# An attention block's start-up: a half store feeding the first head group, own places for batch 1's key and query pieces, and a new order of the value factors

**Trace summary.** One profiled execution on the slowest core, in us unless ns is written; L12 is line 12 of the kernel. 1 busy time (PEld: TensorE's weight loads), 2 busy tenths in 40 slices (PEclk: granted clock), 3 DMA queues, 4 the chain that ended last, 5 costly groups with the idle time before them and its releaser, 6 DMA issues. The chain is left out here.

```text
span 441.6 us, 6346 instructions
## 1 busy us (share of the span) xinstructions
PE 326.9 (74%) x2055; PEld 165.2 (37%) x2055; DVE 310.2 (70%) x868; ACT 195.3 (44%) x338; POOL 205.8 (47%) x274
## 2 busy tenths in 40 slices
PE   0846008659999999998879799969797998969201
PEld 0335006224444444453335344524353554424100
DVE  2665056984888787778897667876987878955353
ACT  0340040013757566575555365634553555568111
POOL 7353034664465567746443756472315424623221
PEclk9956557555999999999898689995988999989855
DMA  7278989270167574738926056498060700000000
GB/s 235 56 247 242 216 299 268 57 154 0 23 137 178 144 153 89 212 120 190 236 84 142 27 108 190 143 189 168 9 147 27 154 4 2 1 3 2 24 0 24
DMA packets 40035, 51.92 MB, mean 118 GB/s; under 512 B 5817, under 2 KB 33081, under 8 KB 39993
## 3 DMA queue, kind: packets, MB, share of 16 engines
q1 hardware_dynamic: 38050, 51.13, 46.7%
q10 hardware_dynamic: 1952, 0.40, 0.5%
HBM read 31.10 MB, written 19.92 MB: 116 GB/s over the span
## 5 line engine op out<-in xcount | busy, mean ns | idle before, releaser
L1107 DVE CUSTOM_DVE_ANT_0 sheet<-SB,sheet 128x512 f32<-128x512 f32 x256 | 169.9, 687 | 49.2 <-PE SB L454 29.9
L683 ACT ACTIVATE PT<-ST 128x512 f32<-128x512 f32 x248 | 143.4, 599 | 128.7 <-PE ST L494 86.8
L830 POOL TENSOR_TENSOR Rm<-sheet,mx 128x512 f32<-128x512 f32 x64 | 67.3, 1051 | 101.6 <-DVE mx L1107 70.4
L489 PE MATMUL ST<-id_sb,Rm 128*128 128x128 f32 x248 | 78.4, 316 | 10.4 <-DMA Qst<-mrows 8.2
L505 PE MATMUL CB<-PT,Vst 128*32 128x512 f32 x512 | 73.6, 649 | 0.4 <-ACT PT L683 0.4
L454 PE MATMUL SB<-Kst,Qst 96*128 96x256 bf16 (+1 forms) x192 | 65.7, 342 | 10.2 <-DVE mx L1107 9.9
L456 PE MATMUL SB<-Kst,Qst 96*128 96x256 bf16 (+1 forms) x192 | 64.8, 338 | 0.0
L491 PE MATMUL ST<-Qst,Kst 99*128 99x384 bf16 (+2 forms) x186 | 55.0, 296 | 0.0
L494 PE MATMUL ST<-Qst,Kst 99*128 99x128 bf16 (+2 forms) x186 | 52.2, 281 | 0.0
L489 PEld LDWEIGHTS ST<-id_sb,Rm 128*128 128x128 f32 x248 | 36.8, 148 | 38.4 <-ACT PT L683 17.5
L1097 DVE TENSOR_TENSOR sheet<-EB,fix_sb 128x512 f32<-128x512 f32 x64 | 44.0, 687 | 5.0
(11 more groups left out here) (158 smaller groups left out, 403.0 us busy)
## 6 DMA issues: line engine op xcount, KB each, us to landing
Kst<-stacks SPq DMA_DIRECT2D x32, 384.0 KB, 5.8
Qst<-stacks SPq DMA_DIRECT2D x32, 384.0 KB, 8.3
stacks<-parts SPq DMA_DIRECT2D x18, 384.0 KB, 3.3
stacks<-parts SPq DMA_DIRECT2D x18, 256.0 KB, 3.3
stacks<-parts SPq DMA_DIRECT2D x18, 128.0 KB, 3.1
stacks<-Rm SPq DMA_DIRECT2D x6, 384.0 KB, 3.3
stacks<-Rm SPq DMA_DIRECT2D x6, 256.0 KB, 3.4
Kst<-stacks SPq DMA_DIRECT2D x16, 96.0 KB, 8.6
```

Of the source, the lines that this page charges most:

```text
L489: s = mm(bank[:, tile], Rm[:, rm_slot(b, c, j), t, :], id_sb[:, :], start=True, stop=True, is_transpose=True)
L683: nc.scalar.activation(PT[:, t % 2, j, :], turned_bank(b, c, 4 * t + j)[:, :], ACT.Exp).then_inc(exp_ready, 1)
L830: nc.gpsimd.tensor_tensor(Rm[:, rm_slot(b, c, j), :, :], scored_diag[j % 2], m, ALU.subtract).then_inc(rm_ready, 1)
L1107: v.tensor_tensor_reduce(out=scored(j % 2, t), in0=score_bank(4 * j + t)[:, :], in1=window(t), scale=1.0, scalar=NEG, op0=ALU.add, op1=ALU ...
```

**Old kernel.**

| | before |
|---|---|
| median of 3 runs | 443.1 us (441.25 to 444.37) |
| the profiled execution, its own time | 443.36 us |
| its span in the trace | 441.6 us |
| granted TensorE clock, mean | 0.844 of full speed |
| PE busy | 326.9 us, 74% |
| DVE busy | 310.2 us, 70% |
| ACT busy | 195.3 us, 44% |
| POOL busy | 205.8 us, 47% |

**Reference program.**

```python
q, k, v = heads(x @ Wq.T + bq), heads(x @ Wk.T + bk), heads(x @ Wv.T + bv)
eq, ek  = heads(x @ Weq.T + beq), heads(x @ Wek.T + bek)
decay   = exp(-0.1 * abs(pos[:, None] - pos[None, :]))
attn    = softmax(q @ k.T * SCALE + 0.5 * (eq @ ek.T * SCALE * decay))
a, p    = sigmoid(x @ amp_w.T + amp_b), tanh(x @ ph_w.T + ph_b) * pi
sup     = v @ mix_w.T + mix_b                                   # per head
mixed   = v + 0.3*a*cos(p)*sup + 0.3*a*sin(p)*roll(sup, 1)
x = layernorm(x + layernorm(x + (attn @ mixed) @ Wo.T + bo))
x = layernorm(x + fp8_gemm(x))
```

**Patch.** The first group is loaded from a store of its own: of the four pieces of batch 0, only the slots that hold all three parts once are stored at first (`SLOTS`, stage 0), then `load_first` fills group 0's stacks from those slots with 15 smaller loads, and the other slots (stages 1 and 2) are stored behind it. Query parts are now kept in reversed order (`place`), so that a slot run is a plain slice. Batch 1's pieces go to places of their own (the unused face of `parts`, and the space of groups 2 and 3 in `Kst`, `key_parts`), so that they don't wait for a store of batch 0. On ScalarE, the value factors (`Exp`, `Tanh`, `Sin`) run before the parts of piece (1, 3), and a first small activation stands at the start. On TensorE, piece 2 of batch 0 is projected first and the amplitude and phase products run before two projections of batch 1. Piece 2 of batch 1 is split on VectorE behind the value chain's short steps. The loads' semaphores are split by kind, and the memsets of GpSimd wait for the weights. The diff, without its blank lines, the declarations of semaphores, the constants' loads and memsets, and lines that only change an index:

```diff
@@ -28,7 +28,7 @@
-KEY_SLOTS = ((0, 3), (3, 2), (5, 1))
+SLOTS = ((0, 3, (0, 0)), (3, 2, (1, 0)), (5, 1, (2, 0)))
...
@@ -256,6 +259,27 @@
+        def key_parts(g):
+            return both_faces(slice(0, P), g)[:, :, 0:3 * S].rearrange("p f (a n) -> p f a n", a=3)
+        def home(n):
+            return key_parts(3) if n == 5 else parts[:, n % 2, :, :, :]
+        def faces(b, k):
+            plain_face = 1 if b == 1 else 0
+            return slice(0, 2) if k >= 2 else slice(plain_face, plain_face + 1)
+        def place(k, i):
+            return i if k % 2 else 2 - i
+        def loaded(g, b):
+            return 16 * LOADS * (b + 1) + (16 * (FIRST_LOADS - LOADS) if g == 0 else 0)
...
@@ -321,40 +344,60 @@
-            def store(what, b, k, s):
+            def store(what, b, k, s, stages=(0, 1, 2)):
                 to = rows_of[b % 2, k % 2]
-                for f in range(1 if k < 2 else 2):
-                    for first, n in KEY_SLOTS:
-                        dst = to[2 if k < 2 else f, first:first + n].rearrange("t r h n -> (r h) t n")
-                        if k % 2 == 1:
-                            src = what[:, f, 0:n, :]
-                        else:
-                            src = what[:, f, 3 - n:4 - n, :].broadcast_to([P, n, S])
-                        sp.dma_start(dst, src).then_inc(s, 16)
+                for stage in stages:
+                    first, n, position = SLOTS[stage]
+                    at = position[k % 2]
+                    for f in range(faces(b, k).start, faces(b, k).stop):
+                        e = 2 if k < 2 else f if k % 2 else 1 - f
+                        dst = to[e, first:first + n].rearrange("t r h n -> (r h) t n")
+                        sp.dma_start(dst, what[:, f, at:at + n, :]).then_inc(s, 16)
             def store_parts(b, k):
                 n = piece(b, k)
                 hold(sp, parts_ready, n)
-                store(parts[:, n % 2, :, :, :], b, k, parts_stored[n % 2])
+                store(home(n), b, k, parts_stored[n % 2])
+            def load_first():
+                heads = slice(0, GH)
+                for side in (1, 0):
+                    for first, n, position in SLOTS:
+                        slots = slice(position[side], position[side] + n)
+                        for kind in range(2):
+                            rows = slice(KE * kind + HD * first, KE * kind + HD * (first + n))
+                            if side == 0:
+                                dst = Qst[rows, 0, :, :, :].rearrange("p f j n -> p f (j n)")
+                            else:
+                                dst = both_faces(rows, 0)
+                            if kind == 0:
+                                src = rows_of[0, side, 0:2, slots, :, heads, :].rearrange("f t r h n -> (t r) f (h n)")
+                            else:
+                                src = rows_of[0, side, 2, slots, :, heads, :].rearrange("t r h n -> (t r) (h n)")
+                                src = src.unsqueeze(1).broadcast_to([HD * n, 2, GH * S])
+                            sp.dma_start(dst, src).then_inc(stacks_in[0], 16)
+                        if side == 1:
+                            sp.dma_start(stack(rows, 0)[:, PLAIN_AT:FACE].rearrange("p (h n) -> p h n", h=GH),
+                                         rows_of[0, 1, 2, slots, :, heads, P:S - P].rearrange("t r h n -> (t r) h n"))\
+                                .then_inc(stacks_in[0], 16)
...
@@ -373,22 +416,30 @@
+            def copy_ones(g):
+                sp.dma_start(stack(slice(KR, KR + MP), g), stack(slice(KR, KR + MP), 0)).then_inc(ones_set[g], 16)
             sp.wait_ge(const_set, 6)
-            for g in range(1, NG):
-                sp.dma_start(stack(slice(KR, KR + MP), g), stack(slice(KR, KR + MP), 0)).then_inc(ones_set, 16)
-            store_parts(0, 0)
-            store_parts(0, 1)
-            sp.wait_ge(early_split, 5)
-            store(parts_early[0], 0, 2, early_stored[0])
-            sp.wait_ge(early_split, 10)
-            store(parts_early[1], 0, 3, early_stored[1])
-            load_stacks(0)
+            copy_ones(1)
+            first_pieces = ((0, parts_ready, 1, home(1), parts_stored[1]), (1, parts_ready, 2, home(2), parts_stored[0]),
+                            (2, early_split, 5, parts_early[0], early_stored[0]),
+                            (3, early_split, 10, parts_early[1], early_stored[1]))
+            for k, split_done, value, what, s in first_pieces:
+                sp.wait_ge(split_done, value)
+                store(what, 0, k, s, (0,))
+            for k, _, _, _, s in first_pieces:
+                sp.wait_ge(s, 16 if k < 2 else 32)
+            load_first()
+            for k, _, _, what, s in first_pieces:
+                store(what, 0, k, s, (1, 2))
             load_stacks(1)
             store_parts(1, 0)
             store_parts(1, 1)
             sp.wait_ge(early_split, 15)
-            store(parts_early[0], 1, 2, early_stored[0])
+            store(key_parts(2), 1, 2, early_stored[0])
             store_parts(1, 3)
+            sp.wait_ge(early_stored[0], 192)
+            copy_ones(2)
...
@@ -551,28 +605,31 @@
-            pe.wait_ge(in_first, 16 * NFIRST)
-            pe.wait_ge(scaled, 7)
+            pe.wait_ge(in_weights, 16 * NWEIGHTS)
+            pe.wait_ge(scaled, 5)
+            project(0, 2, None, 0, EB, early_ready)
+            pe.wait_ge(in_bias, 16 * NBIAS)
             mm(SB[2][:, 0:4], order_sb, braw_sb, start=True, stop=True).then_inc(bias_turned, 1)
-            for k in (0, 2, 1, 3):
-                project(0, k, None, 0, (MB, SB[0], EB, SB[1])[k], early_ready if k > 1 else proj_ready)
+            project(0, 0, None, 0, MB)
+            project(0, 3, None, 0, SB[1], early_ready)
+            project(0, 1, None, 0, SB[0])
             pe.wait_ge(in_rest, 16 * NREST)
             pe.wait_ge(bias_set, 4)
             project(1, 2, early_split, 1, EB, early_ready)
             mm(SB[2][:, 0:P], fix_sb[:, 0, :], id_sb[:, :], start=True, stop=True, is_transpose=True).then_inc(fix_turned, 1)
             mm(ST[0][:, 0:D], wvn_sb[:, :], mix_sb[:, :], start=True, stop=True)
+            pe.wait_ge(vprep, 1)
+            mm(ST[0][:, D:2 * D], bvb_sb[:, :], mix_sb[:, :], start=True, stop=True).then_inc(vp_ready, 1)
             pe.wait_ge(proj_copied, 1)
             project(1, 0, hi_ready, 1)
-            pe.wait_ge(proj_copied, 2)
-            project(1, 1, hi_ready, 2, SB[0])
-            project(1, 3, early_split, 6, SB[1])
-            pe.wait_ge(vprep, 1)
-            mm(ST[0][:, D:2 * D], bvb_sb[:, :], mix_sb[:, :], start=True, stop=True).then_inc(vp_ready, 1)
             for i in range(B * NT):
                 m = mm(ST[1][:, i * 2 * H:(i + 1) * 2 * H], hsT_sb[:, i * P:i * P + P], wap_sb[:, :],
                        start=True, stop=True)
             m.then_inc(vp_ready, 1)
+            pe.wait_ge(proj_copied, 2)
+            project(1, 1, hi_ready, 2, SB[0])
+            project(1, 3, early_split, 6, SB[1])
...
@@ -657,18 +714,20 @@
-                hold(act, parts_stored[n % 2], stored(n - 2))
+                if b >= 2:
+                    hold(act, parts_stored[n % 2], stored(n - 2))
+                to = home(n)[:, faces(b, k), place(k, 0), :]
                 if k < 2:
-                    nc.scalar.activation(parts[:, n % 2, 0, 0, :], bank[:, :], ACT.Identity, bias=bqk_sb[:, k:k + 1]).then_inc(hi_ready, 1)
+                    nc.scalar.activation(to[:, 0, :], bank[:, :], ACT.Identity, bias=bqk_sb[:, k:k + 1]).then_inc(hi_ready, 1)
                 else:
                     hold(act, faced_ready, n)
-                    nc.scalar.activation(parts[:, n % 2, :, 0, :], faced, ACT.Copy).then_inc(hi_ready, 1)
+                    nc.scalar.activation(to, faced, ACT.Copy).then_inc(hi_ready, 1)
             def cast_mid(b, k):
                 n = piece(b, k)
                 hold(act, left_ready, n)
-                f = slice(0, 1 if k < 2 else 2)
-                nc.scalar.activation(parts[:, n % 2, f, 1, :], faced[:, f, :], ACT.Copy).then_inc(mid_ready, 1)
+                left = faced[:, 0:1 if k < 2 else 2, :]
+                nc.scalar.activation(home(n)[:, faces(b, k), place(k, 1), :], left, ACT.Copy).then_inc(mid_ready, 1)
...
@@ -724,20 +785,21 @@
-            cast_hi(1, 3)
             act.wait_ge(in_rest, 16 * NREST)
             act.wait_ge(vprep, 4)
             co = lambda i: co_sb[:, i, :].rearrange("p (i h) -> p i h", h=H)
             nc.scalar.activation(co(0), ap_sb[:, :, 0:H], ACT.Exp, scale=-1.0).then_inc(vact, 1)
             nc.scalar.activation(co(1), ap_sb[:, :, H:2 * H], ACT.Tanh).then_inc(vact, 1)
-            act.wait_ge(vact, 2)
+            act.wait_ge(vact, 3)
             nc.scalar.activation(co_sb[:, 2, :], co_sb[:, 1, :], ACT.Sin, scale=math.pi).then_inc(vact, 1)
-            cast_mid(1, 3)
             act.wait_ge(const_set, 2)
             act.wait_ge(vprep, 5)
```

(98 more changed lines are left out.)

**Effect.** Faster: a run takes 4.2% less time than it did.

| | before | changed |
|---|---|---|
| median | 442.18 us (440.58 to 444.37, 4 runs) | 424.67 us (418.98 to 431.47, 4 runs) |
| ratio, 95% interval | | 0.9583 (0.9509 to 0.9658): faster |
| span of the trace | 441.6 us | 429.7 us |

The account below looks back on a forecast made before the run. The value path, held by ScalarE's 25.49 us wait, bounds the start-up: about 6, 5 and 9 us put first scores near 54 us, 20 us earlier; 3 us given back. Forecast 426 us, 417 to 435.

Parts of the forecast that it names:

- The value path sets the start, not the stacks: Start-up: the value path, not group 0's loads, sets the first scores; half store and first loads land by about 50 us.
- The sum: Start-up: the value path's steps added up, putting the first scores near 54 us, 20 us earlier than 74.65 us.
- this term: Value path's beginning: biased amplitudes, at 37.25 us before, come some 3 us earlier through the reordered TensorE products.
- its second condition: ScalarE has also done its casts by the time the biased amplitudes come, some 3 us earlier than 37.25 us.
- 6, 5 and 9 us: Value path: factors with VectorE's short steps, split of batch 1's piece, value products with the first small steps.
- The 3 us given back: After the first scores: 3 us of the 20 us lost again to late constants and maxima that travel beside stores.
- late constants: Constants end perhaps 8 us later, while VectorE needs them some 20 us earlier, near 92 us, just about when they land.
- maxima that travel beside the stores: Maxima share the saturated DMA engines with the stores; with the late constants, 3 us given back.
- After the start-up nothing changes: Rest of the kernel after the start-up: no change in time.

**Why the prediction was right.**

**The main cause.** Most of the measured gain, from 442.18 to 424.67 us (ratio 0.9583), comes from one wait that is gone: in front of the cast of batch 1's last key piece, ScalarE had stood 25.49 us until a store freed the piece's buffer at 58.70 us. The value factors stood behind that cast in ScalarE's queue, and the first group's scores, which stand behind the value products in TensorE's queue, began at 74.65 us; now they begin at 57.09 us (56.33 us in a second profile). A buffer of its own for that one piece, put into the old kernel and nothing else, moved the first scores to 57.64 us and the time to 427.40 us (ratio 0.9768, 0.9667 to 0.9869; the whole change 0.9642, 0.9499 to 0.9786, in the same set of runs). That is 17.0 of the 17.6 us of the earlier start, and about two thirds of the gain; whether the other edits make the last third is not shown, since the intervals overlap.

**The value path sets the start, not the stacks: right.** With the half store taken out of the changed kernel, group 0's loads went out 5.4 us later, landed at about 50 us, and the scores began at 55.78 us, no later. The half store, the largest part of the diff, moves a load that has slack; its worth could not be told from zero (0.9738, 0.9592 to 0.9883, without it; 0.9642, 0.9499 to 0.9786, in the same set of runs with it).

**The sum, 20 us forecast, 17.56 us measured.** The prediction put the start of the factors at 34.25 us, with the amplitudes 3 us earlier than before and ScalarE's casts done by then. It was 34.21 us, but the amplitudes came 9 us earlier, at 28.06 us, and ScalarE's casts were the last to come, so this term is right by its second condition. Behind it the prediction had 6, 5 and 9 us for the factors with VectorE's short steps, the split of batch 1's piece and the value products. Measured: 7.3 us to the end of VectorE's short steps, 6.65 us for the split of batch 1's piece, 8.65 us for the value products. The terms that were too small are the two on VectorE that run beside GpSimd: a step of 0.29 us took 2.45 us and a cast of 0.69 us took 2.08 us while GpSimd's products of 2.34 and 2.12 us ran. The Trainium skill, page "SBUF — State Buffer", section "Who interferes with whom", says that VectorE and GpSimd share a pair of ports, that copies, casts and `tensor_scalar` operations can need it, and that whoever comes second waits for the whole instruction. The trace agrees in that both instructions ended just after GpSimd's. The rearrangement that these terms price bought little: with the private buffer alone, in the old order, the factors ran from 38.31 us on and the scores began at 57.64 us, only 0.6 us behind; there VectorE had split the piece ahead of its steps for the factors instead of behind them.

**The order of ScalarE is a smaller part.** In the old kernel, the factors ahead of the casts, without a buffer for the piece, began the scores even earlier, at 54.64 us, but gained only 9.2 us by the second group (432.04 us, ratio 0.9833), because GpSimd waited 24.07 us for the late cast and VectorE 9.79 us for GpSimd. In the changed kernel, where the buffer is free, putting the order back cost 1.3 to 2.0 us at the first scores; the time, 427.62 us (ratio 0.9675, 0.9601 to 0.9749), can't be told from the changed kernel's.

**The 3 us given back: there in one profile, not in the other.** Two profiles of the changed kernel (spans of 429.7 and 421.0 us) differ here. The prediction named two reasons, late constants and maxima that travel beside the stores. The constants landed about 6.5 us later than before (8 us forecast) and were used without a wait, at 98.17 us in the first profile and at 92.84 us in the second, near the 92 us that were forecast. The maxima made the loss: in the first profile TensorE waited 8.14 us for two 12 KB copies where the old kernel waited 3.91 us, and the lead over the old kernel fell from 17.56 to 13.85 us between the first and the second group. In the second profile the wait was 3.46 us and nothing was given back (18.35 us, then 19.19 us). The long wait is no exception: it was 8.77 us with the private buffer alone, 9.24 us without the half store and 7.55 us with ScalarE's order put back. It was not the stores that made it but what SyncE issued from group 2's loads on, within 0.1 us of the copies in the first profile: with that held until the copies had landed, the wait was 1.04 us. So the median of 424.67 us lies 1.3 us from the forecast with a start 2.4 us later than the sum had it and a loss that comes and goes for another reason than the one named; that the two meet so closely is partly luck. The Trainium skill, "Trainium Kernel Development and Optimization", section "Key Constraints", says that DMAs of all issuing engines run on the same 16 DMA engines and interleave; the trace agrees, since an own queue did not shield the copies (12.8 us from issue to use, 5.7 us with the loads held).

**"After the start-up nothing changes": not quite.** The lead is constant from the second to the seventh group, and then moves in the loop, by up to 2.5 us in the first profile and 4.6 us in the second. The two profiles end 8.7 us apart; 5.3 us of that are there at the second group, most of it from the wait for the maxima, 8.14 us in one and 3.46 us in the other. What makes the other 3.4 us stays open.

**What to carry to other kernels.**

When a start-up stands still, look for the first wait in the queue of every engine that the next stage needs: here a transfer that nobody waited for at the front held a buffer, one cast in front of unrelated work waited for that buffer, and the other three engines stood still behind it. Give such a piece a place that is not in use yet (here the space of a group that is loaded later) before moving loads about; moving the other work ahead of the wait helps only those engines that don't also pass through it. And after a stage starts earlier, look at which small, urgent copy now goes out together with a bulk load.

**What the runs showed of the hardware.**

- Two copies of 12 KB on ScalarE's DMA queue were usable 12.8 us after their issue when a group's five loads were issued on SyncE's queue at the same time, 8.1 us when the loads came 1.5 us later, and 5.7 us when the loads were held back. That the 1.5 us made the difference is not shown: in a kernel where the copies went out some 4 us behind one group's loads and 1.2 us ahead of another's, they were usable only after 13.9 us.
- A VectorE scalar operation of 0.29 us took 2.45 us, and a cast of 0.69 us took 2.08 us, beside an operation on GpSimd that had begun 0.04 us and 0.60 us earlier.
